# Inverse roots and the values' remainders moved from GpSimd to VectorE and ScalarE, and another order in the threshold turn

## The diff under test

The three rounds that refine the inverse roots of the norms leave GpSimd (four operations each) for VectorE (three each), at positions 0, 3 and 4 of step 3. The values' remainders leave GpSimd: VectorE subtracts at step 0 of the next iteration, ScalarE copies the second part in the same step, and VectorE subtracts again in step 1. The save of the values and ScalarE's next copy of the projections wait for the later signals. In the threshold turn the operations after the reciprocal are interleaved in another order, with one more pair of buffers in use, and fewer of them wait for the operation directly before.

```diff
--- before.py
+++ after.py
@@ -291,7 +291,6 @@
         s_x = csig("s_x", ln(), 16)
         s_var = csig("s_var", ln())
         s_rstd = csig("s_rstd", ln())
-        s_norm2 = csig("s_norm2", front())
         s_inv = csig("s_inv", front())
         s_xn = csig("s_xn", ln())
         s_xnT = csig("s_xnT", front())
@@ -308,7 +307,9 @@
         s_rest = csig("s_rest", front(2))
         s_part1 = csig("s_part1", front())
         s_vp1 = csig("s_vp1", front())
-        s_vparts = csig("s_vparts", front())
+        s_vrest = csig("s_vrest", lambda i: on("front", prev(i)))
+        s_vp2 = csig("s_vp2", lambda i: on("front", prev(i)))
+        s_vparts = csig("s_vparts", lambda i: on("front", prev(i)))
         s_parts = csig("s_parts", front())
         s_operands = csig("s_operands", lambda i: 2 * on("front", prev(i)), 16, DMA_CREDIT)
         s_stack = csig("s_stack", lambda i: N_STACK * on("front", prev(i)), 16, DMA_CREDIT)
@@ -545,7 +546,7 @@
                     sp.dma_start(x_in[:, :, :], x_v[i + 3]).then_inc(s_x.sem, 16)
                 if on("front", prev(i)):
                     rv = ring(sp, i, 1, RING_V)
-                    wait(sp, s_vparts, i, 0)
+                    wait(sp, s_vparts, i, 1)
                     sp.dma_start(value_dram[i + 1],
                                  v_parts[:, bass.ds(rv, 1), :, :, :].rearrange("p r t h v -> p (r t h v)")).then_inc(s_saved.sem, 16)
                     wait(sp, s_base, i, 0)
@@ -908,7 +909,7 @@
                         wait_full(act, i, g, "x")
                         act.activation(xnT[:, :], px[:, 0:S], ACT.Identity, accum_out=xsum[:, 0:1]).then_inc(s_xnT.sem, 1)
                     if g == 2 and fr:
-                        wait(act, s_vparts, i, 0)
+                        wait(act, s_vparts, i, on("front", prev(i)))
                         wait_full(act, i, g, "x")
                         act.copy(qkvg[:, :, 0:2 * D], px[:, 0:2 * S].rearrange("p (t c) -> p t c", t=T)).then_inc(s_qkvg.sem, 1)
                     if g == 6 and fr:
@@ -940,6 +941,10 @@
                         act.activation(sq[:, :, :], qkvg[:, :, 0:2 * D], ACT.Square).then_inc(s_sq.sem, 1)
                     sign(1, g)
                     sign(2, g)
+                    if g == 0 and on("front", prev(i)):
+                        wait(act, s_vrest, i, 1)
+                        act.copy(v_parts[:, bass.ds(ring(act, i, 1, RING_V), 1), :, :, DH:2 * DH].rearrange("p r t h d -> p (r t) h d"),
+                                 v_rest[:, :, :].rearrange("p t (h d) -> p t h d", h=H)).then_inc(s_vp2.sem, 1)
                     if g == 5 and fr:
                         wait(act, s_rest, i, 2)
                         act.copy(parts[:, 1, :], rest[:, :]).then_inc(s_part1.sem, 1)
@@ -1009,6 +1014,7 @@
                 r_next = ring(dve, i, 2, RING_V) if fr else None
                 r_t0 = ring(dve, i, 1, 2) if on("front", prev(i)) else None
                 r_back = ring(dve, i, -5, RING_V) if bk else None
+                r_last = ring(dve, i, 1, RING_V) if on("front", prev(i)) else None
                 px = slot[SLOT["x"]]
 
                 def at(r_buf, r):
@@ -1023,7 +1029,18 @@
                         chain.wait()
                         chain.add(dve.tensor_scalar(norm2[:, :], norm2[:, :], NORM_FLOOR ** 2, None, ALU.max))
                         chain.wait()
-                        dve.tensor_scalar(inv[:, :].bitcast(I32), norm2[:, :].bitcast(I32), -0.5, ROOT_BITS, ALU.mult, ALU.add).then_inc(s_norm2.sem, 1)
+                        chain.add(dve.tensor_scalar(inv[:, :].bitcast(I32), norm2[:, :].bitcast(I32), -0.5, ROOT_BITS, ALU.mult, ALU.add))
+                    if g == 3 and pos in (0, 3, 4):
+                        chain.wait()
+                        chain.add(dve.tensor_tensor(inv_t[:, :], inv[:, :], inv[:, :], ALU.mult))
+                        chain.wait()
+                        chain.add(dve.scalar_tensor_tensor(out=inv_t[:, :], in0=inv_t[:, :], scalar=-0.5, in1=norm2[:, :], op0=ALU.mult, op1=ALU.mult))
+                        chain.wait()
+                        ins = dve.scalar_tensor_tensor(out=inv[:, :], in0=inv_t[:, :], scalar=1.5, in1=inv[:, :], op0=ALU.add, op1=ALU.mult)
+                        if pos < 4:
+                            chain.add(ins)
+                        else:
+                            ins.then_inc(s_inv.sem, 1)
                     if (g, pos) == (3, 1):
                         wait_full(dve, i, 3, "x")
                         dve.tensor_tensor(at(base_r, r_next), px[:, 0:S].rearrange("p (t d) -> p t d", t=T), x_in[:, :, :],
@@ -1095,6 +1112,18 @@
                         dve.scalar_tensor_tensor(out=t0_next[:, bass.ds(r_t0, 1)].rearrange("p r t h -> p (r t) h"), in0=dev[:], scalar=Z0, in1=mean[:], op0=ALU.mult, op1=ALU.add).then_inc(s_t0.sem, 1)
                         dve.tensor_scalar(step_next[:, bass.ds(r_t0, 1)].rearrange("p r t h -> p (r t) h"), dev[:], KAPPA, None, ALU.mult).then_inc(s_t0.sem, 1)
 
+                def value_piece(g, pos):
+
+                    r = r_last
+                    vp = lambda k: v_parts[:, bass.ds(r, 1), :, :, k * DH:(k + 1) * DH].rearrange("p r t h d -> p (r t) h d")
+                    vr = v_rest[:, :, :].rearrange("p t (h d) -> p t h d", h=H)
+                    if (g, pos) == (0, 0):
+                        wait(dve, s_vp1, i, 0)
+                        dve.tensor_tensor(vr, qkvg[:, :, 2 * D:3 * D].rearrange("p t (h d) -> p t h d", h=H), vp(0), ALU.subtract).then_inc(s_vrest.sem, 1)
+                    if (g, pos) == (1, 2):
+                        wait(dve, s_vp2, i, 1)
+                        dve.tensor_tensor(vp(2), vr, vp(1), ALU.subtract).then_inc(s_vparts.sem, 1)
+
                 def norm_piece(g, pos):
 
                     if (g, pos) in ((5, 0), (5, 3)):
@@ -1136,6 +1165,7 @@
                 def piece(g, pos):
                     if on("front", prev(i)):
                         moment_piece(g, pos)
+                        value_piece(g, pos)
                     if fr:
                         front_piece(g, pos)
                     if on("ln", i):
@@ -1416,24 +1446,23 @@
                         tt(t_f, r_m[:], t_lo, ALU.add, but=gap)
                     if moving:
                         tt(u_b[:], u_den[:], u_w[:], ALU.mult, but=gap)
-                        ts(u_b[:], u_b[:], -1.0, ALU.mult, 2.0, ALU.add)
-                        tt(u_w[:], u_w[:], u_b[:], ALU.mult)
-                    if moving:
-                        tt(u_w[:], u_w[:], elo, ALU.mult)
                         tt(u_ti[:], hi, lo, ALU.subtract, but=1)
+                        ts(u_b[:], u_b[:], -1.0, ALU.mult, 2.0, ALU.add, but=1)
                         tt(u_tn[:], u_e[:], flat(step_r[f][:]), ALU.mult, but=1)
+                        tt(u_w[:], u_w[:], u_b[:], ALU.mult, but=1)
+                        tt(u_in[:], u_e[:], u_e[:], ALU.mult, but=1)
+                        tt(u_w[:], u_w[:], elo, ALU.mult, but=1)
+                        ts(u_in[:], u_in[:], (SLACK / 2) ** 2 + 0.25, ALU.is_gt, but=1)
                         tt(u_ti[:], u_ti[:], u_w[:], ALU.mult, but=1)
-                        tt(u_in[:], u_e[:], u_e[:], ALU.mult, but=1)
+                        ts(u_b[:], u_den[:], BRACKETED, ALU.is_lt, but=1)
                         tt(u_ti[:], u_ti[:], lo, ALU.add, but=1)
-                        ts(u_b[:], u_den[:], BRACKETED, ALU.is_lt, but=1)
+                        tt(u_b[:], u_b[:], u_in[:], ALU.mult, but=1)
                         tt(u_ti[:], u_ti[:], t3, ALU.subtract, but=1)
-                        ts(u_in[:], u_in[:], (SLACK / 2) ** 2 + 0.25, ALU.is_gt, but=1)
+                        tt(u_e[:], u_tn[:], u_in[:], ALU.mult, but=1)
                         tt(u_ti[:], u_ti[:], u_tn[:], ALU.subtract, but=1)
-                        tt(u_tn[:], u_tn[:], u_in[:], ALU.mult, but=1)
-                        tt(u_b[:], u_b[:], u_in[:], ALU.mult, but=1)
-                        tt(u_tn[:], u_tn[:], t3, ALU.add, but=1)
+                        tt(u_e[:], u_e[:], t3, ALU.add, but=1)
                         tt(u_ti[:], u_ti[:], u_b[:], ALU.mult, but=1)
-                        tt(flat(thr[f][:, 1:4]), u_tn[:], u_ti[:], ALU.add)
+                        tt(flat(thr[f][:, 1:4]), u_e[:], u_ti[:], ALU.add)
 
                 def settle(g):
 
@@ -1488,17 +1517,6 @@
                     pool.wait_ge(s_tables, 4)
                     pool.tensor_tensor(tri, tri_f, ones_col[:, 0:1].broadcast_to([P, P]), ALU.mult).then_inc(s_tables, 1)
                     pool.tensor_tensor(unit_id, unit_f, ones_col[:, 0:1].broadcast_to([P, NU]), ALU.mult).then_inc(s_tables, 1)
-                if on("front", i):
-
-                    wait(pool, s_norm2, i, 1)
-                    for k in range(3):
-                        tt(inv_t[:, :], inv[:, :], inv[:, :], ALU.mult)
-                        tt(inv_t[:, :], inv_t[:, :], norm2[:, :], ALU.mult)
```

(14 more changed lines are left out.)

## The program it belongs to

```python
xn = layernorm(x)
q, k, v = (heads(xn @ W + b) for W, b in ((Wq, bq), (Wk, bk), (Wv, bv)))   # 16 heads of 8
qn = q / max(norm(q), 1e-12); kn = k / max(norm(k), 1e-12)
scores = qn @ kn.T / (sigmoid(mean(xn, rows) @ Wt + bt) + 0.5)
attn = softmax over the 64 largest of each row, 0 elsewhere
out = (attn @ v) @ Wo + bo
gate = sigmoid(xn @ Wg + bg)
result = x + gate * out + (1 - gate) * xn + xn @ sign(weight).T
```

## Baseline

| | |
|---|---|
| median of 3 runs | 2023.39 us (2022.52 to 2024.62) |
| profiled execution | 2020.38 us, span 2018.4 us |
| TensorE matmul busy | 1596.0 us, 79% |
| VectorE busy | 1672.7 us, 83% |
| ScalarE busy | 1525.3 us, 76% |
| GpSimd busy | 1524.8 us, 76% |
| mean granted TensorE clock | 0.900 |

### One profiled run, no edit

How to read it: one execution, slowest core, us unless ns; L and a number is a source line. 1 busy time by engine, 2 the same in 40 slices (tenths; PEclk the granted TensorE clock), 3 DMA queues, 4 the chain that set the end, 5 groups by cost and what they waited for, 6 DMA issues and landing times. The chain is left out here.

```text
span 2018.4 us, 69773 instructions
## 1 busy us (share of the span) xinstructions
PE 1596.0 (79%) x21949; PEld 1248.1 (62%) x21950; DVE 1672.7 (83%) x3809; ACT 1525.3 (76%) x2198; POOL 1524.8 (76%) x4113
## 2 busy tenths in 40 slices
PE   2467888989998898988889998899998888776322
PEld 1245666767777677767767777677777777654211
DVE  5222799999999999999999999999999999887555
ACT  2255798888888888888888888888888988653310
POOL 5465788888888888888888888888888888785200
PEclk9855999999999999999999999999999999885555
DMA  1211111111111111111111111111111110000010
GB/s 34 79 58 50 57 50 48 52 49 46 52 53 53 53 53 53 53 51 41 50 53 52 48 49 49 49 50 52 43 53 53 53 53 13 9 8 7 13 57 27
DMA packets 87093, 92.18 MB, mean 46 GB/s; under 512 B 7072, under 2 KB 82400, under 8 KB 82400
## 3 DMA queue, kind: packets, MB, share of 16 engines
q1 hardware_dynamic: 85344, 90.02, 13.0%
q10 hardware_dynamic: 1664, 1.05, 0.2%
HBM read 45.95 MB, written 41.16 MB: 43 GB/s over the span
## 5 line engine op out<-in xcount | busy, mean ns | idle before, releaser
L629 PE MATMUL slot<-q_stack,k_stack 128*128 (+1 forms) x5120 | 818.4, 291 | 192.9 <-DVE mask_d L1201 129.0
L857 ACT ACTIVATE mask_a<-slot 128x1024 bf16<-128x1024 f32 x768 | 763.5, 1024 | 109.8 <-PE slot L629 97.1
L629 PEld LDWEIGHTS slot<-q_stack,k_stack 128*128 (+1 forms) x5120 | 485.5, 100 | 420.1 <-issue 179.8
L1152 DVE MAX8 top<-p_sel 128x8 f32<-128x256 f32 x1024 | 387.0, 418 | 49.7 <-issue 43.0
L1201 DVE TENSOR_SCALAR mask_d<-slot 128x1024 bf16<-128x1024 f32 x256 | 310.7, 1214 | 65.2 <-PE slot L629 62.5
L660 PE MATMUL p_sel<-k_stack,q_stack 128*128 (+1 forms) x1024 | 267.8, 285 | 27.8 <-DVE top L1152 23.2
L663 PE MATMUL p_sel<-neg_ident,mask_d 128*128 128x128 bf16 x2048 | 269.4, 228 | 0.0
L640 PE MATMUL p_cnt<-half_bf,mask_a 128*128 128x1 bf16 x6144 | 232.5, 164 | 14.8 <-ACT mask_a L857 14.1
L640 PEld LDWEIGHTS p_cnt<-half_bf,mask_a 128*128 128x128 bf16 x6144 | 216.9, 97 | 27.4 <-ACT mask_a L857 15.8
L663 PEld LDWEIGHTS p_sel<-neg_ident,mask_d 128*128 128x128 bf16 x2048 | 207.0, 101 | 16.9
L680 PE MATMUL slot<-v_parts,p_hi 128*128 (+1 forms) x2048 | 159.4, 178 | 33.4 <-DVE p_lo L1218 18.5
(11 more groups left out here) (254 smaller groups left out, 3257.3 us busy)
## 6 DMA issues: line engine op xcount, KB each, us to landing
k_stack<-parts_scratch SPq DMA_DIRECT2D x32, 576.0 KB
q_stack<-parts_scratch SPq DMA_DIRECT2D x96, 192.0 KB
parts_scratch<-parts SPq DMA_DIRECT2D x64, 192.0 KB, 2.2
value_scratch<-v_parts SPq DMA_DIRECT2D x32, 200.0 KB, 2.1
q_stack<-thrT SPq DMA_DIRECT2D x320, 12.0 KB
x_in<-in_L_attn_x SPq DMA_DIRECT2D x32, 128.0 KB, 2.2
base_scratch<-base_r SPq DMA_DIRECT2D x32, 128.0 KB, 1.8
gate_scratch<-gate_r SPq DMA_DIRECT2D x32, 128.0 KB, 1.7
```

The lines of the kernel that those rows point to most:

```text
L629: mm = pe.matmul(slot[SLOT[st]][:, hh * 512 + kt * S:hh * 512 + (kt + 1) * S], operand(k_stack, st, h, kt * P, P), operand(q_stack, st, h, ...
L857: act.activation(mask_a[j][:, :, :, :].rearrange("p a t s -> p (a t s)"), slot[SLOT[C[j]]][:, :], ACT.Sign).then_inc(s_mask[j].sem, 1)
L1152: ins = dve.max(top8[gp // 4][:, qt, hp, :], p_sel[:, qt * S:(qt + 1) * S])
```

## Measured

Slower: a run takes 1.4% more time than it did.

| | before | after |
|---|---|---|
| median | 2022.95 us (2016.65 to 2024.62, 4 runs) | 2050.43 us (2045.81 to 2052.45, 4 runs) |
| ratio | | 1.0141, interval 1.0124 to 1.0158 |
| span of the profiled execution | 2018.4 us | 2050.7 us |
| VectorE busy | 1672.7 us | 1733.8 us |
| TensorE busy | 1596.0 us | 1610.5 us |

The change made the kernel slower, by 27.5 us between the medians. The rows that answer to the earlier trace rows: busy time per engine from 800 to 1100 us, and waits from 900 to 1220 us (us in total, times, longest), of the kernel after.

A forecast was written before the change was run, and what follows sets the result against it. The prediction took VectorE together with TensorE to bound the loop: 3.2 us added, 1.3 us net per iteration, times 32 is 42 us, less a few us in the fill, 38 us. It forecast 2061 us, range 2022 to 2092.

The forecast's parts named there:

- What bounds the kernel: VectorE with TensorE, GpSimd not: Steady loop: VectorE busy 279.6 and TensorE 270.5 of 300 us; GpSimd idles about 2.7 us per iteration, no engine waiting for it.
- What VectorE gets: 3.2 us per iteration: Added VectorE work: nine 128x64 operations at 0.27 us, hop included, and two 128x256 at 0.42 us, 3.2 us per iteration.
- What is hidden: 1.6 us at the mask waits, some more elsewhere, so 1.3 us net: VectorE's mask waits hide 1.6 of 3.2 us; other waits and less GpSimd traffic give some back, leaving 1.3 us per iteration.
- The roots and the values weighed alike: VectorE's nine small operations and two 128x256 ones were summed as one load of 3.2 us per iteration.
- The wait absorbs what stands just before it: Six new operations just before the mask of step 4 on VectorE would remove its 0.97 us wait for the scores.
- Times 32 iterations, 42 us: Whole loop: the net 1.3 us per iteration, paid in 32 iterations, makes 42 us of loss.
- the few us that the prediction gave the fill: In the fill, a shorter chain of roots on VectorE than on GpSimd saves a few us, taking 42 to 38 us.
- The strongest way to the other side: it all fits into the waits: VectorE's waits hold all 3.2 us and its other operations run shorter: about 2015 us; chance of faster 0.16.

## Review

### Why the prediction came out right, and where its steps were off

The kernel became slower, as forecast, because VectorE's nine operations for the inverse roots overfill step 3 of the iteration. With the roots alone moved the kernel took 2053.6 us, a ratio of 1.0158 (1.0142 to 1.0174); with the values' remainders alone moved 0.9994 (0.9979 to 1.0010); with the turn's order alone 1.0001 (0.9990 to 1.0013). Moving the roots alone costs as much as the whole change: the step grew from 6.60 to 7.49 us, the mask of step 4 comes later, and TensorE's wait for that mask grew from 0.51 to 1.37 us. That it is VectorE's load is shown by nine such operations added to VectorE with GpSimd left as it was: 2056.6 us, ratio 1.0181 (1.0164 to 1.0199). The forecast was 2061 us and 38 us of loss; measured were 2050.4 us and 27.5 us (25 to 32 us by the interval). The direction and its mechanism were right. The size came near by luck in part, since a cost that the prediction did not have, TensorE's clock, is in it.

- **What bounds the kernel: VectorE with TensorE, GpSimd not.** Right. The prediction took GpSimd's freed time to buy nothing directly. GpSimd was relieved of 202 us of work and the kernel got no faster; from 900 to 1220 us its waits for the counts came to 76.5 us.
- **What VectorE gets: 3.2 us per iteration.** Right. In one iteration the three rounds took 0.78 and 1.52 us, the values' operations 0.58 and 0.38 us from start to the next start, 3.26 us. The first of the values' operations ran between 0.41 us (values alone moved) and 0.66 us.
- **What is hidden: 1.6 us at the mask waits, some more elsewhere, so 1.3 us net.** The net per iteration came out (1.33 us over 24 iterations, 53.15 to 54.48), but by luck: 0.2 to 0.5 us of it come with falls of the granted clock, and single iterations with as many falls before and after differ by 0.8 to 1.1 us (53.36 against 54.20 us with one fall in step 0; 52.80 or 53.00 against 53.93 us with none). So more was hidden than the prediction took, and not where it took it. The wait of 0.97 us before the mask of step 4 did go, but the masks' waits in all fell only from 9.5 to 6.6 us in six iterations, 1.6 to 1.1 us each, since the masks of steps 1 and 5 now wait longer. The rest lay in operations that ran shorter or stood closer together. In step 3, nine operations as pure load beside an unchanged GpSimd took 2.61 us and the step grew by 1.33 us; 0.97 us went into the wait and 0.31 us into the hand-overs between operations (from the second MAX8 to the product behind it 0.33 instead of 0.42 us, for one). With GpSimd's roots gone the step grew by 0.89 us. The 0.44 us between are VectorE's operations running shorter beside a quieter GpSimd: the round of three at the start of the step took 0.98 us beside GpSimd's roots and 0.67 us without, the product of 128x1024 behind it 1.33 and 1.21 us. The Trainium skill, "GPSIMD Engine Reference", section Specifications, has GpSimd share its SBUF interfaces with VectorE, with contention for VectorE's instructions that run in a 2-port mode or have two inputs in SBUF. These have two inputs, and the trace agrees for that round; three like them later in the same step kept to 0.21, 0.23 and 0.30 us beside the last of GpSimd's roots.
- **The roots and the values weighed alike.** The sum took all 3.2 us as one load. That step failed: alone, the values' operations cost nothing, with an iteration of 52.94 us against 52.80 and 53.00 us before, all without a fall of the clock. Steps 0 and 1, which hold them, took 13.00 us with them and 13.01 us without, two small operations there running 0.47 us shorter; step 2 took 0.49 us more, two small ones there running 0.49 us longer, and steps 4 and 6 took 0.39 us less. Step 3 had no such room for nine. In the full change steps 0 and 1 took 13.61 us in an iteration without a fall (from 889.24 us), so beside the roots the values' operations did not stay free there; the total shows no more than the roots' loss all the same.
- **The wait absorbs what stands just before it.** Too narrow: most of a load anywhere in the step goes into it. The scores that the mask of step 4 waits for come over a chain beside VectorE's: its mask of step 3 frees a slot, then come scores, ScalarE's exponential and sign masks, the counts and the next scores. In the kernel before, with the start and duration of each:

```profile
1058.45 1.12 ACT L935 ACTIVATE probs<-slot,scale_now 128x1024 f32<-128x1024 f32 x1
...
1059.46 1.94 ACT L857 ACTIVATE mask_a<-slot 128x1024 bf16<-128x1024 f32 x2
...
1061.21 0.59 PE L640 MATMUL p_cnt<-half_bf,mask_a 128*128 128x1 bf16 x16
...
1061.69 1.31 PE L629 MATMUL slot<-q_stack,k_stack 128*128 x8
```

  Three added operations at the start of the step, 1.02 us of load, lengthened it by only 0.27 us and the kernel by 4 us (ratio 1.0019, 1.0006 to 1.0032), though they are far from the wait. The two chains touch, so it was not all free: TensorE waited 0.23 us for a MAX8 that they delayed, its scores came later, and 0.45 us of the mask's wait were left unused.
- **Times 32 iterations, 42 us.** This term was mis-sized. The 1.33 us are paid only where all stages are full: 24 iterations from the 8th to the 32nd, 31.8 us. Before that the kernel got 1.7 us faster (of the few us that the prediction gave the fill), after it 2.2 us slower; in all 32.3 us between the two profiled executions, and 27.5 us between the medians.
- **The strongest way to the other side: it all fits into the waits.** The whole change would then have come to about 2015 us; the values alone did fit (2019.9 us), the roots did not.
- **Not in the prediction at all: TensorE's clock.** In the changed kernel TensorE's wait for VectorE's mask at step 4 is 1.37 us, and in four of twelve iterations the granted clock then fell from 1.00 to 0.51 (2.4 to 1.2 GHz), with step 4 at 7.01 us against about 6.0 us. With the roots alone moved it fell there in about every second iteration, a likely reason why that kernel, with less work moved, was no faster than the full change. With six operations added beside an unchanged GpSimd it came in one iteration of four, 7.75 against 6.00 us. So the loss is not in proportion to the load: 1.02 us of load cost 4 us, 1.92 us cost 33 us, 2.61 us about 37 us. Against the kernel before, which has no fall in step 4 but other small losses there (6.24 us as a mean), the roots alone cost step 4 another 0.23 us per iteration, beside the 0.89 us of step 3. They cost steps 0 and 1 another 0.32 us, where nothing was added: in step 0 the clock was low in 8 of 13 iterations before and in all of them with the roots moved. The four kernels whose step 3 took 7.46, 7.49, 7.49 and 7.93 us all came to an iteration of 54.57 to 54.62 us; the one with the longest step 3 had no falls in step 4. What decides whether the clock falls was not settled, nor that the longer wait brings it: with nine operations added TensorE waited 1.63 us at the same place, and it never fell there.

### What to carry to other kernels

Where several engines work in lockstep, take the slack of a step from the chain that ends it on the other side, and not from the gap's place in the order alone. Compare new work with the slack of its own step: here 0.97 us in step 3 for 2.3 us of work, while 0.7 us of work in steps 0 and 1, moved alone, cost nothing. Freed time of an engine that waits anyway buys nothing by itself; its quiet is worth what the neighbour's operations get shorter, 0.44 us per iteration here. Multiply a steady gain or loss by the iterations in which all stages run, not by all. Before a difference of two traces is read as a cost, compare iterations in which the granted clock fell equally often.

### What was not expected of the hardware

- With the roots alone moved the granted clock fell from 1.00 to 0.51 at a wait of TensorE of only 1.37 us, in about every second iteration and not in the others, which had the same work and the same wait; each fall made the step 1.0 us longer. In the kernel before it fell in step 0, once in a wait of 0.70 us (ahead of the scores at 984.56 us). A small delay of VectorE may so cost a second time through TensorE; that the delay brings the fall is not shown, since a wait of 1.63 us at the same place, with nine operations added, brought none.
- Small VectorE operations of 128x64 stretched from 0.21 to 0.33, and from 0.23 to 0.36 us, beside GpSimd's roots, which are as small, but not each time. In the kernel before, one operation of 128x32 took 0.49 us beside a GpSimd operation of 128x192, and 0.19 us with the values alone moved, when GpSimd ran smaller ones there. Operations with one tensor input stretch as well: 0.19 to 0.40 and 0.21 to 0.49 us beside GpSimd operations of 128x128.
